# Dense attention: the place of the copy of a quad's output sums, and of what follows it

## The diff under test

ScalarE's `copy_o` of a quad moves from the first step of the next quad (`u == 0`), behind its two keeps, to the quad's own last step (`u == 6`), again behind the two keeps and ahead of the exponentials. On TensorE `z_sums` moves from `u == 0`, behind the weighings, to `u == 2`, ahead of the weighings; `project` moves from `u == 2` to `u == 4`, where it stands between the weighings and `spread_maxima`. On VectorE `weights` moves from `u == 2` to `u == 4`, and `add` from `u == 4` to `u == 6`. No instruction is added or removed.

```diff
@@ TensorE, emit
                         for x in scored_in(g, limit):
                             score(it, x)
+                        if u == 2 and (g > 2 or not first and g == 2):
+                            z_sums(it, g - 2 - UNITS)
                         if g >= 0:
                             weigh(it, g)
                             weigh(it, g + 1)
-                        if u == 0 and (g > 0 or not first and g == 0):
-                            z_sums(it, g - UNITS)
-                        if u == 2 and (g > 2 or not first and g == 2):
-                            project(it, g - 2 - UNITS)
+                        if u == 4 and (g > 4 or not first and g == 4):
+                            project(it, g - 4 - UNITS)
                         if u == 4 and g >= -4 and g - 2 + AHEAD < limit:
                             spread_maxima(it, g - 4 + UNITS)
@@ ScalarE, emit
                         for x in scored_in(g, limit):
                             keep(it, x)
-                        if g % UNITS == 0 and (g > 0 or not first and g == 0):
-                            copy_o(it, g - UNITS)
+                        if g % UNITS == UNITS - 2 and g >= 0:
+                            copy_o(it, g - UNITS + 2)
                         for x in exped_in(g, limit):
                             exp(it, x)
 
                 heads(act, emit)
-                copy_o(NH3 - 1, N - UNITS)
@@ VectorE, emit
-                        if u == 2 and g > 0 and lag:
-                            weights(it, g - 2 - UNITS)
+                        if u == 4 and g > 0 and lag:
+                            weights(it, g - 4 - UNITS)
                         if u == 4 and g >= -4 and g - 2 + AHEAD < limit:
                             negate(it, g - 4 + UNITS)
-                        if u == 4 and g > 0 and lag:
-                            add(it, g - 4 - UNITS)
+                        if u == 6 and g > 0 and lag:
+                            add(it, g - 6 - UNITS)
```

## The computation

```python
def _L3_ffn_ref(x, Wq, Wkv, Ws, Wo, bo):
    s = jax.nn.sigmoid(x @ Ws)
    vals, idx = jax.lax.top_k(s, TOPK)                       # TOPK = 3 of H = 8
    scores = jnp.zeros_like(s).at[bi, ti, idx].set(vals)
    ...                                                      # q, kv: heads of DH = 64
    attn = jax.nn.softmax(jnp.einsum('bhid,bhjd->bhij', q * DH ** (-0.5), k), axis=-1)
    out = jnp.einsum('bhij,bhjd->bhid', attn, v)
    proj = jnp.einsum('bhtd,hde->bhte', out, Wo) + bo[None, :, None, :]
    return jnp.einsum('bhte,bth->bte', proj, scores)
```

## Baseline

| what | before |
| --- | --- |
| time, median of 3 (lowest to highest), us | 7039.09 (7031.95 to 7046.81) |
| profiled execution: its time / its span, us | 7038.57 / 7036.8 |
| granted TensorE clock, mean | 0.84 |
| busy over the span: TensorE, VectorE, ScalarE, GpSimd | 70%, 73%, 65%, 26% |
| copies of output sums: number, first and last start, us | 64, 5285.6 and 7013.3 |

### Profiler output for the unedited kernel

How to read it: one execution, slowest core, us unless ns; L and a number is a source line. 1 busy time by engine, 2 the same in 40 slices (tenths; PEclk the granted TensorE clock), 3 DMA queues, 4 the chain that set the end, 5 groups by cost and what they waited for, 6 DMA issues and landing times. The chain is left out here.

```text
span 7036.8 us, 79313 instructions
## 1 busy us (share of the span) xinstructions
PE 4957.1 (70%) x21771; PEld 1733.9 (25%) x21771; DVE 5166.7 (73%) x6576; ACT 4579.4 (65%) x6443; POOL 1831.0 (26%) x1241
## 2 busy tenths in 40 slices
PE   5799898597488684333335877877767777777786
PEld 2233333232122121000001222222233333333332
DVE  5799993434667564898866999999737777677776
ACT  3666662334555356998976999999816565565555
POOL 0377670000200000000000000000006666666666
PEclk7899999698699797555557999999968888888888
DMA  0000000000221211000002322322220101101010
GB/s 18 26 1 0 0 0 17 15 0 16 87 49 26 44 37 25 0 0 3 0 27 64 46 38 39 45 37 43 38 36 16 31 15 30 30 15 30 15 30 12
DMA packets 205406, 176.49 MB, mean 25 GB/s; under 512 B 145522, under 2 KB 186750, under 8 KB 196830
## 3 DMA queue, kind: packets, MB, share of 16 engines
q1 hardware_dynamic: 205038, 172.33, 12.4%
HBM read 121.05 MB, written 51.23 MB: 24 GB/s over the span
## 5 line engine op out<-in xcount | busy, mean ns | idle before, releaser
L2183 DVE TENSOR_REDUCE cs_neg<-cs_s_ps 128x1 f32<-128x1024 f32 x1024 | 1184.5, 1213 | 80.0 <-PE cs_s_ps L2047 57.3
L2101 ACT ACTIVATE cs_E<-cs_s_ps,cs_neg 128x1024 f32<-128x1024 f32 x1024 | 1137.3, 1116 | 82.6 <-DVE cs_neg L2183 65.7
L2505 POOL TENSOR_TENSOR da_psum<-da_psum,da_P 128x1024 f32<-128x1024 f32 x384 | 907.7, 2364 | 597.8 <-ACT da_P L2469 544.6
L2465 ACT ACTIVATE da_P<-da_s_ps 128x1024 f32<-128x1024 f32 x512 | 515.9, 1021 | 533.8 <-DVE da_run L2531 456.6
L2397 PE MATMUL da_o_ps<-da_P,da_v 128*64 128x512 f32 x2048 | 563.4, 674 | 286.0 <-ACT da_o_sb L2475 280.5
L2469 ACT ACTIVATE da_P<-da_P 128x1024 f32<-128x1024 f32 x512 | 533.7, 1057 | 201.0 <-DVE da_P L2552 181.4
L1474 PE MATMUL hypb_o_ps<-hypb_P,hypb_vq 128*32 128x512 f32 (+3 forms) x640 | 194.6, 933 | 607.9 <-DVEq L1865 403.8
L2387 PE MATMUL da_s_ps<-da_q,da_k 64*128 64x512 f32 x2048 | 602.7, 713 | 20.1 <-DMA da_v<-vf 15.9
L2531 DVE TENSOR_TENSOR da_run<-da_s_ps,da_run 128x1024 f32<-128x1024 f32 x256 | 305.9, 1218 | 422.0 <-PE da_s_ps L2387 419.9
L2552 DVE TENSOR_TENSOR da_P<-da_P,da_lift 128x1024 f32<-128x1024 f32 x512 | 599.4, 1211 | 2.7
L2047 PE MATMUL cs_s_ps<-cs_q,cs_k 64*128 64x512 bf16 x2048 | 401.5, 396 | 273.6 <-ACT cs_E L2101 231.8
(11 more groups left out here) (447 smaller groups left out, 9590.9 us busy)
## 6 DMA issues: line engine op xcount, KB each, us to landing
da_q<-qf SPq DMA_DIRECT2D x32, 512.0 KB, 9.0
da_k<-kf SPq DMA_DIRECT2D x32, 512.0 KB, 11.1
cs_q<-q_parts SPq DMA_DIRECT2D x384, 32.0 KB
cs_k<-k_parts SPq DMA_DIRECT2D x384, 32.0 KB
qf<-cs_side_sb SPq DMA_DIRECT2D x32, 256.0 KB, 3.4
kf<-cs_side_sb SPq DMA_DIRECT2D x32, 256.0 KB, 4.4
vf<-cs_side_sb SPq DMA_DIRECT2D x32, 256.0 KB, 5.2
da_v<-vf SPq DMA_DIRECT2D x16, 512.0 KB, 11.9
```

What stands on the lines that cost most here:

```text
L2101: act.activation(E[:, seg.slot(t, E_RING), h, :], s_ps[:, seg.slot(u, RING, 2), :], ACT.Exp, bias=neg[:, g, j, h:h + 1], accum_out=z[:, g, ...
L2183: dve.tensor_reduce(neg[:, g, j, h:h + 1], s_ps[:, seg.slot(u, RING, 2), :], AX.X, ALU.max, negate=True).then_inc(maxed, 1)
L2465: act.activation(P[:, g % RING, :, :], s_ps[:, g % SLOTS, :, :], ACT.Copy).then_inc(copied, 1)
L2505: pool.tensor_tensor(psum[:, :, :], psum[:, :, :], P[:, g % RING, :, :], ALU.add).then_inc(pooled, 1)
```

## Forecast, written ahead of the run

Order, not a full engine, was taken to bound the stage: TensorE's wait for the copy delays scores. A cycle falls from 27.31 to 22.25 us, 5.06 times 64 is 324, 7039 - 324 = 6715 us; range 6650 to 6810, 8 in 10.

## Measured

Change in run time: -1.3%.

| what | before | after |
| --- | --- | --- |
| time, median (lowest to highest), us | 7039.16 (7031.95 to 7046.81) | 6946.65 (6939.59 to 6965.83) |
| ratio to before, 95% interval | 1 | 0.9873 (0.985 to 0.9895) |
| granted TensorE clock, mean of the span | 0.84 | 0.847 |
| copies of output sums: first and last start, us | 5285.6, 7013.3 | 5279.9, 6916.8 |
| mean cycle of a quad, (last - first) / 63, us | 27.4 | 26.0 |

The account below looks back on a forecast made before the run.

Parts of the forecast that it names:

- TensorE's wait of 3.97 us for the copy and VectorE's idle 5.96 us close: Last stage, each quad: TensorE no longer waits for the copy (280.5 us in all), and VectorE's idle stretch before scores closes.
- The copy costs ScalarE 0.59 us and nobody waits for it: ScalarE, each quad: the copy starts after the quad's last weighing, about when two keeps end, costing only its own 0.59 us.
- VectorE's work of 19.84 us a quad stays: Last stage: VectorE's work per quad, 581.20 / 800 x 27.31 = 19.84 us, was carried unchanged into the new cycle.
- the forecast cycle of 22.25 us: Each quad: VectorE's work 19.84, its other idle time 1.51 and projection 0.9 us; 5.06 us less than before.
- No engine is full; VectorE, busy 581.20 of 800 us, is the nearest: Last stage: no engine's load was taken to hold the cycle; order was, with VectorE the nearest to full.
- GpSimd doesn't bind yet: Last stage: GpSimd, busy 517.71 of 800 us, has 17.7 us of work a quad and was not expected to limit it.
- The projection, now ahead of the spreading of the maxima, costs about 0.9 us: TensorE, each quad: projection ahead of spreading and scores 2 and 3 takes 1.16 us, of which about 0.9 was charged.
- Slower if TensorE, with shorter gaps, is granted half its clock: TensorE's 21.2 busy us a quad become 36.9, the kernel about 7650 us; chance of any slower result 0.03.

## Review

### Why the prediction was wrong: the idle stretch closed, but VectorE's work grew by 4 us a quad

Main cause of the outcome. Moving the copy of the output sums ended TensorE's wait for it, and that made the kernel faster: with the copy alone moved it took 6879.3 us, with everything else moved but not the copy 7044.2 us, as before (7039). But the freed engines now work at the same time, and three VectorE instructions that read both sources from SBUF stand still while GpSimd adds: the join of the two chains of maxima, the maximum of 512 columns behind it, and the product of 4 columns that makes the weights. Their stretch is 4.08 us of each of 64 quads. With GpSimd's additions cut to 16 columns and nothing else touched the changed kernel took 6688.0 us instead of 6946.7, 259 us less, and 64 x 4.08 = 261. So close a match is in part luck: in other versions the same VectorE time cost from nothing to somewhat more than its length.

- "TensorE's wait of 3.97 us for the copy and VectorE's idle 5.96 us close": right. The weighing's idle time behind the copy, 280.5 us before, is gone from the profile. From the windows of the stage, VectorE's idle time a quad fell from 7.5 to 2.1 us, 5.4 us; the forecast counted on 5.96 less 0.9.
- "The copy costs ScalarE 0.59 us and nobody waits for it": right. It is 0.59 us long, and the next weighing waits 1.06 us for exponentials, not for the copy. The row sums, too, found GpSimd's totals ready.
- "VectorE's work of 19.84 us a quad stays": this step failed. It was read from a kernel in which these instructions fell into a stretch where GpSimd sat idle for 8.4 us. After, VectorE is busy 644.63 / 700 x 26.0 = 23.9 us a quad: the maximum of 512 columns 2.54 us instead of 0.69, the product of 4 columns 2.18 instead of 0.17, the join 1.45 instead of 1.23. Add 4.08 to the forecast cycle of 22.25 us and it is 26.3; measured, 25.5 in the median and 26.0 in the mean.
- "No engine is full; VectorE, busy 581.20 of 800 us, is the nearest": misread. TensorE stood at 621.91 of the same 800 us. The sum didn't rest on it, and after the change VectorE is the fullest.
- "GpSimd doesn't bind yet": right of its total of 17.7 us a quad, but the wrong question. It was not too slow; it was running at the wrong moments.
- "The projection, now ahead of the spreading of the maxima, costs about 0.9 us": not borne out. Behind the spreading the changed kernel took 6955.9 us, and in the best complete kernel, with the stretched instructions repaired, the same move changed nothing (6690.2 against 6689.7). With GpSimd's additions small, the order of the changed kernel had a cycle of 21.71 us, 0.5 below the forecast.
- "Slower if TensorE, with shorter gaps, is granted half its clock": it didn't happen. The clock granted from 5300 to 6600 us rose from 0.87 to 0.90. In 53 of 62 cycles a group of scores takes up to 3.8 us instead of 2.0, but so it does in 51 of 62 of the kernel before.

That the cause is the second source in SBUF, and not the load, was shown with GpSimd's work complete: with one source of the maximum and of the product moved to PSUM and the join made needless, the maximum takes 0.69 us and the product 0.16 us under a running addition, and the kernel 6747.6 us. The Trainium skill gives the rule in "SBUF — State Buffer", section "Who interferes with whom": a VectorE instruction with two SBUF inputs contends with a GpSimd instruction that reads SBUF, and the ports that they share are an exclusive lock, so that the issue order decides who waits. The traces agree: a product of 4 columns that began 0.18 us after an addition took 2.19 us and ended 0.02 us behind it. It also goes the other way: an addition that began during the join took 3.11 us instead of 2.37.

The repairs don't add up. The product alone made short gave 6950.3 us, no gain: VectorE's wait for the first scores of a cycle grew from 61.7 to 180.7 us in 1300. The maximum alone gave 6857.6 us, 89 us less, and both 199. The 60 us that are left to 6688.0 go with a new wait of 2.0 us a quad, for ScalarE's copy of a quad's first scores, which the single chain of maxima brought; with VectorE's steps reordered around it the complete kernel took 6689.7 us.

The size was tested without GpSimd as well. In the version with both repairs, 2.0 us of added VectorE work a quad ahead of the maximum gave 6874.5 us, behind the product 6902.7 us, and both together 7022.8 us: 2.0, 2.4 and 4.3 us a quad. The 275 us of both are more than the 199 us between the changed kernel and this version, for about the same VectorE time; why was not tested. With everything but the copy moved the product was stretched to 2.2 us at no loss (7044.2 us), as VectorE had idle time. A stretch costs what the order around it leaves no room for.

Open: what makes TensorE's clock fall. The slow scores come in the kernel before (51 of 62 cycles), with stretched VectorE instructions (53 of 62) and with added VectorE work alone (31 to 53 of 62), and hardly with both repairs (5 of 61). But filling TensorE's wait of 3.67 us with small products left them as they were (6943.5 and 6968.4 us). Why the moves of row sums and projection cost 67 us beside the copy, and nothing (6747.6 against 6748.8 us) once the stretch is gone, is explained only by argument: with the copy alone moved the projection, not the scores, stood first behind that wait.

### What to carry to other kernels

Before adding up an engine's busy time for a schedule with more overlap, ask which of its instructions read two SBUF sources and what GpSimd does at that moment in the new order; a row measured while GpSimd was idle is not a price. A VectorE instruction much longer than its columns, ending just behind a GpSimd one, is the sign of it, and one source in PSUM removed it here (0.69 us again). Look at the waits that the rewrite brings with it; here a single chain of maxima brought one of 2.0 us a quad. When two stretched instructions share a cycle, repair both before judging: alone the repairs gave 0 and 89 us, together 199. And read the busy share together with the idle time: the same stretched product cost nothing where VectorE had room.

### What the runs showed that was not expected

A product of 4 columns can cost 2.2 us, as much as the GpSimd instruction beside it. Two repairs on one cycle were worth less apart (0 and 89 us) than together (199). And in every kernel, the one before too, five of the 63 cycles, each eight quads (one head) behind the last, take 29 to 36 us (one 41) instead of the usual 21 to 27, whatever the order; there ScalarE sits idle with nothing to wait for, as in the trace with the row-sum products repeated twice:

```profile
6316.63 1.94 ACT L2472 ACTIVATE da_P<-da_s_ps 128x1024 f32<-128x1024 f32 x2 [7.72 <-issue]
6317.71 3.79 PE L2387 MATMUL da_s_ps<-da_q,da_k 64*128 64x512 f32 x8 [7.67 <-ACT da_P L2472]
```

The cause of this was not looked for.
